# Mixture of experts over tokens sorted by expert, in place of every expert over every token

## The edit

The routed turns are gone; the four shared turns stay. The tokens are taken in two halves of 8 batches. For each half the kernel works out, for each of the two experts that a token has chosen, the row of a table in which the expert's tokens lie together, padded to whole blocks of 128 rows: at most 23 blocks per half. A row's place is the expert's first block plus the rank of the token among those of the expert; ranks and counts come from products with a triangular matrix. GpSimd scatters the normed rows into that table in DRAM by indirect transfers (16 per half, each of 128 rows of 512 bytes). Groups of up to four blocks are read back, transposed, and put through the expert of their block: TensorE loads the expert's offset into a register and adds it to the weights' address. A block has four up pieces of 128x128, four Gelus with biases from a table by block, two passes on VectorE, and 12 down products. Outputs are stored in DRAM in sorted order, gathered back by indirect transfers (8 per chunk) and added with the routing weights. Chunks 0 and 1 are then updated, normed and projected after the last block; chunks 2 and 3 at steps 9 and 20 of the next attention, whose steps for the queries of chunks 2 and 3, and the matching key steps and writes, are later by 8 or less. The first two score units are in the attention itself again. All buffers that the query stacks use are zeroed once, not three times.

```diff
-TURNS = [(SHARED, c) for c in range(NC)] + [(e, c) for c in range(NC) for e in range(SHARED)]
+TURNS = [(SHARED, c) for c in range(NC)]
+EXPERTS_OF = 2
+HALF = NB // 2
+BLOCKS = (EXPERTS_OF * HALF * P + SHARED * (P - 1)) // P
+GROUPS = [(h, i, min(4, BLOCKS - i)) for h in range(2) for i in range(0, BLOCKS, 4)]
+RING = 3
+LEAD = 3
+BIAS_AT = (4, 9, 14, 19)
...
+            def scatter(h):
+                for b in range(HALF * h, HALF * (h + 1)):
+                    for k in range(EXPERTS_OF):
+                        pool.indirect_dma_start(xsort[h], bass.IndirectOffsetOnAxis(IDX[:, k, b:b + 1], 0),
+                                                sorted_input(b), None).then_inc(scattered[h], 16)
+            def gather(c):
+                h = c // 2
+                for at in range(2):
+                    pool.wait_ge(y_put[at], 16 + 16 * 3 * (h + 1))
+                for i in range(BC):
+                    for k in range(EXPERTS_OF):
+                        b = BC * c + i
+                        pool.indirect_dma_start(gathered_rows(c, k)[:, P * i:P * (i + 1)], None, ysort[h],
+                                                bass.IndirectOffsetOnAxis(IDX[:, k, b:b + 1], 0)).then_inc(y_in[c], 16)
+            pool.wait_ge(route, 3)
+            scatter(0)
+            scatter(1)
+            gather(0)
+            gather(1)
+            gather(2)
+            first_stacks(1)
+            gather(3)
...
+                def ranks():
+                    pe.wait_ge(route, 2)
...
+                def expert_of(weights, i, e):
+                    return weights[:, P * i:NE * CT][:, bass.ds(e, P)]
+                def sorted_up(j):
+                    q, i = group_of(j)
+                    e = pe.value_load(ETAB[0:1, j:j + 1], min_val=0, max_val=SHARED * CT)
+                    pe.wait_ge(xt_lo[1], NC + q + 1)
+                    pe.wait_ge(gelu_done, NI * NC + max(j - RING + 1, 0))
+                    tok = slice(P * i, P * (i + 1))
+                    for n in range(NI):
+                        mm = product3(bank[j % RING][:, P * n:P * (n + 1)], expert_of(UPF, n, e), expert_of(ULF, n, e),
+                                      XST[:, q % RING, 0, tok], XST[:, q % RING, 1, tok])
+                    mm.then_inc(up_mm, 1)
+                    return e
+                def sorted_down(j, e):
+                    pe.wait_ge(split_done, NI * NC + j + 1)
...
+                    for n in range(NI):
+                        w = slice(P * n, P * (n + 1))
+                        mm = product3(bank[4 + q % 2][:, P * i:P * (i + 1)], GSH[:, j % RING, w], GSL[:, j % RING, w],
+                                      expert_of(DNF, n, e), expert_of(DLF, n, e), start=n == 0, stop=n == NI - 1)
+                    mm.then_inc(dn_mm, 1)
+                expert_transposes(3, bank[6])
+                logits()
+                up(1)
+                ranks()
                 for n in range(LAST + 1):
-                    if n < LAST:
+                    if 1 <= n < LAST:
                         up(n + 1)
...
                     down(n)
...
+                pe.wait_ge(gelu_done, NI * NC)
+                keep_awake(24, bank[0])
+                pe.wait_ge(route, 4)
+                sorted_transposes(0)
+                e = {0: sorted_up(0)}
+                for j in range(2 * BLOCKS):
+                    q = group_from(j + LEAD)
+                    if q is not None:
+                        sorted_transposes(q)
+                    if j + 1 < 2 * BLOCKS:
+                        e[j + 1] = sorted_up(j + 1)
+                    sorted_down(j, e.pop(j))
...
+                for c in range(2):
+                    transposes(1, c, bank[6])
...
+                    queries(1, c, bank[7])
...
+                def sorted_gelu(j):
+                    act.wait_ge(up_mm, NI * NC + j + 1)
+                    act.wait_ge(split_done, NI * NC + max(j - RING + 1, 0))
+                    for i in range(NI):
+                        w = slice(P * i, P * (i + 1))
+                        ins = act.activation(GS[:, j % RING, w], bank[j % RING][:, w], ACT.Gelu, bias=BT[:, j, i:i + 1],
+                                             scale=BT[:, j, NI:NI + 1])
+                    ins.then_inc(gelu_done, 1)
...
+            def gathered(c):
+                dve.wait_ge(y_in[c], 16 * EXPERTS_OF * BC)
+                acc = expert_sum(c)
+                for k in range(EXPERTS_OF):
+                    for i in range(BC):
+                        cols, b = slice(P * i, P * (i + 1)), BC * c + i
+                        ins = dve.scalar_tensor_tensor(out=acc[:, cols], in0=gathered_rows(c, k)[:, cols], scalar=WK[:, k, b:b + 1],
+                                                       in1=acc[:, cols], op0=ALU.mult, op1=ALU.add)
+                    order(ins)
...
+                def sorted_split(j):
+                    dve.wait_ge(gelu_done, NI * NC + j + 1)
...
+                    order(dve.tensor_scalar(GSH[:, at, :], GS[:, at, :], BT[:, j, NI + 1:NI + 2], None, ALU.mult))
+                    low(dve, GSL[:, at, :], GS[:, at, :], BT[:, j, NI + 1:NI + 2], GSH[:, at, :]).then_inc(split_done, 1)
...
                 lo_part(1, 3, bank[6])
+                router_logits()
+                choose(0)
+                choose(1)
+                positions()
+                block_tables()
                 split(0)
+                split(1)
+                combine(0)
+                routing_weights()
...
+                for c in range(2):
+                    gathered(c)
+                    expert_update(c)
+                    chunk_stats(c)
+                    inverse_root(MV, slice(BC * c, BC * (c + 1)))
+                    for b in range(BC * c, BC * (c + 1)):
+                        normed(1, b)
+                    lo_part(2, c, bank[6])
+                    query_lo(1, c)
```

More of the change, by code:

```diff
@@ L270, in flamingo @@
         R12 = sb("R12", [P, 2, NB])
+        TRI = sb("TRI", [P, 2, P], F16)
+        KEY = sb("KEY", [P, EXPERTS_OF, NB, SHARED])
+        M16 = sb("M16", [P, NB, SHARED], F16)
+        WK = sb("WK", [P, EXPERTS_OF, NB])
+        IDX = sb("IDX", [P, EXPERTS_OF, NB], U32)
+        CNT = sb("CNT", [P, 2, SHARED], I32)
+        PS = sb("PS", [P, 2, 2, 4 + SHARED])
+        ETAB = sb("ETAB", [P, 2 * BLOCKS], I32)
+        BT = sb("BT", [P, 2 * BLOCKS, NI + 2])
         MKH = sb("MKH", [NB, 2, P], F16)
@@ L288, in flamingo, with sorted_input, shared_sum, expert_sum @@
         GL = region(15360, 2048, F16).rearrange("p (s i t) -> p s i t", s=2, i=NI)
-        ACC = region(17408, 2048).rearrange("p (b h) -> p b h", b=NB)
+        UPF, ULF, DNF, DLF = (region(2304 * i, 2304, F16) for i in range(4))
+        GS = region(9216, 1536).rearrange("p (s t) -> p s t", s=RING)
+        GSH = region(10752, 768, F16).rearrange("p (s t) -> p s t", s=RING)
+        GSL = region(11520, 768, F16).rearrange("p (s t) -> p s t", s=RING)
+        XST = region(12288, 1536, F16).rearrange("p (s k t) -> p s k t", s=RING, k=2)
+        YS = region(13824, 1024).rearrange("p (s t) -> p s t", s=2)
+        XS = region(14848, 1536).rearrange("p (s t) -> p s t", s=RING)
+        PRV = PR[:].rearrange("p s t -> p (s t)")
+        T9 = PRV[:, 1104:1518].rearrange("p (h j e) -> p h j e", h=2, e=NE)
+        EB = PRV[:, 1518:1886].rearrange("p (h j e) -> p h j e", h=2, e=SHARED)
+        def sorted_input(b):
+            at = 18432 + P * b if b < HALF else 17408 + P * (b - HALF)
+            return region(at, P)
+        def shared_sum(c):
+            return PR[:, c, :]
+        def expert_sum(c):
+            return PR[:, c, :] if c < 2 else region(16384 + CT * (c - 2), CT)
+        def gathered_rows(c, k):
+            if c == 0:
+                return XT32[:, 512 + 1024 * k:1024 + 1024 * k]
+            return region((18432, 9216, 10240)[c - 1] + CT * k, CT)
         UPRAW = region(9216, 4608).rearrange("p (e i) -> p e i", e=NE)
@@ L440, in stack_keys, with load_group, store_group, sorted_rows @@
                 sp.dma_start(SK[:, slot, :].rearrange("p (g t) -> p g t", g=NG), k).then_inc(stack_in[slot], 16)
+            def load_group(q):
+                h, first, size = GROUPS[q]
+                sp.wait_ge(scattered[h], 16 * EXPERTS_OF * HALF)
+                if q < RING:
+                    sp.wait_ge(dn_mm, NC)
+                else:
+                    sp.wait_ge(xt_mm[1], NC + q - RING + 1)
+                rows = xsort[h][P * first:P * (first + size)]
+                sp.dma_start(XS[:, q % RING, 0:P * size].rearrange("p (i d) -> p i d", i=size),
+                             rows.rearrange("(i p) d -> p i d", p=P)).then_inc(sort_in[q % RING], 16)
+            def store_group(q):
+                h, first, size = GROUPS[q]
+                sp.wait_ge(y_cp, q + 1)
+                rows = ysort[h][P * first:P * (first + size)]
+                sp.dma_start(rows.rearrange("(i p) d -> p i d", p=P),
```

(137 more changed lines are left out.)

243 lines of the change are left out of this document (118 added, 125 removed).

## What the kernel has to compute

```python
def _L0_ffn_ref(x, gate_w, bias, up_w, up_b, down_w, down_b, sw_up, sb_up, sw_down, sb_down):
    xf = x.reshape(-1, h)                                  # H = 128, I = 512, E = 8, K = 2
    scores = jax.nn.sigmoid(xf @ gate_w + bias)
    top_scores, top_idx = jax.lax.top_k(scores, K)
    top_scores = top_scores / (jnp.sum(top_scores, axis=-1, keepdims=True) + 1e-06)
    w = jnp.zeros((T, E)).at[jnp.arange(T)[:, None], top_idx].add(top_scores)
    up = jnp.einsum('th,ehi->tei', xf, up_w) + up_b
    hact = jax.nn.gelu(up, approximate=False)
    eo = jnp.einsum('tei,eih->teh', hact, down_w) + down_b
    combined = jnp.einsum('teh,te->th', eo * 0.1, w)
    shared = (jax.nn.gelu(xf @ sw_up + sb_up, approximate=False) @ sw_down + sb_down) * 0.1
    out = shared + combined
    return out / (jnp.max(jnp.abs(out), axis=-1, keepdims=True) + 1e-06)

x = x + jnp.tanh(g_xattn[0]) * _L0_xattn_ref(_layernorm(x), ...)
x = x + jnp.tanh(g_ffn[0]) * _L0_ffn_ref(_layernorm(x), ...)
x = x + jnp.tanh(g_xattn[1]) * _L1_xattn_ref(_layernorm(x), ...)
```

## The kernel as it stood

| | before |
|---|---|
| device time, median of 3 | 848.34 us (847.66 to 849.76) |
| the profiled execution | 849.29 us, span 847.5 us |
| busy: TensorE, VectorE, ScalarE, GpSimd | 676.5, 667.8, 535.3, 248.1 us |
| granted TensorE clock, mean over the span | 0.941 of full speed |

### Its profile

How to read it: one execution, slowest core, us unless ns; L and a number is a source line. 1 busy time by engine, 2 the same in 40 slices (tenths; PEclk the granted TensorE clock), 3 DMA queues, 4 the chain that set the end, 5 groups by cost and what they waited for, 6 DMA issues and landing times. The chain is left out here.

```text
span 847.5 us, 22579 instructions
## 1 busy us (share of the span) xinstructions
PE 676.5 (80%) x8680; PEld 516.4 (61%) x8680; DVE 667.8 (79%) x1741; ACT 535.3 (63%) x943; POOL 248.1 (29%) x324
## 2 busy tenths in 40 slices
PE   0488899699999999969978877999979307588782
PEld 0366687467777776758867666888864106266661
DVE  5898876887788898888797386766768997778977
ACT  2355687699999999926755650666555444166670
POOL 4641186200000020012378262433412300334433
PEclk9999999999999999999999998999998758789995
DMA  6486320100000101023320102233110000223201
GB/s 244 129 252 190 97 78 3 26 2 2 2 1 2 33 14 33 2 101 85 83 77 15 26 19 57 66 87 82 29 27 1 0 0 12 64 60 73 54 4 50
DMA packets 90716, 46.21 MB, mean 55 GB/s; under 512 B 72809, under 2 KB 87570, under 8 KB 90226
## 3 DMA queue, kind: packets, MB, share of 16 engines
q1 hardware_dynamic: 83874, 38.22, 16.2%
q0 software_dynamic: 6736, 6.55, 2.8%
HBM read 30.80 MB, written 16.65 MB: 56 GB/s over the span
## 5 line engine op out<-in xcount | busy, mean ns | idle before, releaser
L1315 ACT ACTIVATE PR<-bank 128x512 f32<-128x512 f32 x256 | 151.4, 593 | 119.7 <-PE bank L828 63.5
L1695 DVE TENSOR_REDUCE NM<-bank 128x4 f32<-128x512 f32 x256 | 172.6, 678 | 25.3 <-PE bank L755 23.5
L826 PE MATMUL bank<-SQ,SK 128*128 128x128 f16 x1024 | 132.3, 221 | 0.2 <-ACT PR L1315 0.2
L755 PE MATMUL bank<-SK,SQ 128*128 128x128 f16 x1024 | 112.7, 225 | 23.8 <-DVE NM L1695 15.1
L146 DVE SCALAR_TENSOR_TENSOR REGION<-REGION,HS 128x512 f16<-128x512 f32 x144 | 104.5, 762 | 29.5 <-ACT REGION L1359 28.6
L1352 ACT ACTIVATE REGION<-bank,EXPERTS 128x512 f32<-128x512 f32 x144 | 108.3, 779 | 5.9 <-PE bank L698 5.0
L755 PEld LDWEIGHTS bank<-SK,SQ 128*128 128x128 f16 x1024 | 81.9, 102 | 44.9 <-DVE NM L1695 16.4
L654 POOL DMA_DIRECT2D SQ<-NMR x128 | 69.7, 546 | 129.2 <-DVE NMR L146 119.4
L696 PE MATMUL bank<-REGION 128*128 128x128 f16 x576 | 98.4, 219 | 4.4 <-DVE REGION L146 4.2
L1359 ACT ACTIVATE REGION<-REGION,EXPERTS 128x512 f16<-128x512 f32 x144 | 100.4, 727 | 0.0
L698 PE MATMUL bank<-REGION 128*128 128x128 f16 x576 | 98.3, 219 | 0.0
(11 more groups left out here) (320 smaller groups left out, 1578.5 us busy)
## 6 DMA issues: line engine op xcount, KB each, us to landing
SK<-kscr SPq DMA_DIRECT2D x64, 128.0 KB, 2.6
SQ<-qscr SPq DMA_DIRECT2D x224, 32.0 KB, 2.3
kscr<-PJH SPq DMA_DIRECT2D x32, 128.0 KB, 2.2
qscr<-PJH SPq DMA_DIRECT2D x32, 128.0 KB, 2.1
REGION<-up_w_in SPq DMA_DIRECT2D x3, 768.0 KB, 6.5
REGION<-down_w_in SPq DMA_DIRECT2D x3, 768.0 KB, 7.0
kscr<-PJL SPq DMA_DIRECT2D x16, 128.0 KB, 2.3
qscr<-PJL SPq DMA_DIRECT2D x16, 128.0 KB, 2.2
```

The lines of the kernel that those rows point to most:

```text
L755: mm = pe.matmul(dst[:, cols], SQ[:, slot, j, cols], SK[:, slot, cols], start=L != 2, stop=True)
L826: mm = pe.matmul(dst[:, cols], SK[:, slot, cols], SQ[:, slot, j, cols], start=L != 2, stop=L in NEAR)
L1315: act.activation(PR[:, m % 4, :], bank[2 + m % 2][:], ACT.Exp, scale=float(DK) ** -0.5).then_inc(exp_done, 1)
L1695: ins = dve.tensor_reduce(to, bank[n % 2][:].rearrange("p (g t) -> p g t", g=NG), AX.X, ALU.max, negate=True)
```

## Timing with the edit

Slower: a run takes 4.9% more time than it did.

| | before | after |
|---|---|---|
| device time, median of 4 | 848.5 us | 889.5 us |
| ratio to before, 95% interval | | 1.049 (1.046 to 1.052) |
| span of the profiled execution | 847.5 us | 888.5 us |
| busy: TensorE, VectorE, ScalarE, GpSimd | 676.5, 667.8, 535.3, 248.1 us | 635.8, 627.2, 452.3, 306.2 us |

The kernel became 41 us slower, though TensorE, VectorE and ScalarE are each busy 41 to 83 us less. The stretches that answer to the earlier trace rows are these (start:end, length, each engine's busy time, granted clock, DMA share, GB/s). They are the front with the four shared turns, the 46 blocks, the tail of chunks 0 and 1, and the next attention to its last exponential.

The account below looks back on a forecast made before the run. TensorE and ScalarE were both taken to bound the expert stage. Removing 180 us of routed turns, less 85, 16, 6, 26, 14 and 3 us of new work, saved 30 us: 818 us, 8 times in 10 between 793 and 852.

Parts of the forecast that it names:

- 46 blocks: Routed part of the expert stage: 46 blocks of 128 rows replace 32 routed turns of 180 us and make 85 us.
- tail of chunks 0 and 1: After the last block: two chunks summed, updated, normed and projected with no expert work beside them, 26 us instead of overlap.
- the price of a block of 128 rows: Block stretch: ScalarE's four Gelus at 0.35 to 0.45 us and a quarter of two evacuations, some 1.85 us per block.
- four shared turns and front, from the old first Gelu: Before the blocks: shared turns 22 us, VectorE's serial operations 16 us, scatter, landing and reading back sticking out about 6 us.
- longer next attention: Next attention: the other two chunks move into it, 14 us, and its first two units move too, 3 us.
- the stage before: Old expert stage: 36 turns of about 5.6 us, the 32 routed ones 180 us, all on the path.
- The step that failed: Within a block: TensorE's 24 narrow products and VectorE's two passes stay below ScalarE's some 1.85 us.
- The strongest rival in the prediction: Blocks: register-addressed weights stretch TensorE to 2.6 us a block, 120 us instead of 85; about 865 us in all; slower 0.16.
- Its other half: Scatters and gathers, in the strongest way to a slower time: indirect transfers take 2 us each, adding another 12 us.
- VectorE's serial work: Before the first shared turn can finish: some 35 dependent small operations at about 0.29 us and four larger ones, 16 us.

## Afterwards

### Why the prediction was wrong

The forecast was 818 us, 30 us less than before; the kernel took 889.5 us, 41 us more. The main cause is the price of a block of 128 rows: 3.07 us where 1.85 was assumed, 141.4 us for 46 blocks instead of 85. That is 56 of the 71 us by which the forecast missed. TensorE's stream of register instructions sets this price, and behind it the short lead of the up products: with weights at fixed addresses and a second block started ahead a block took 2.25 us and the kernel 853.9 us, 36 us less.

| term | forecast | measured |
|---|---|---|
| four shared turns and front, from the old first Gelu | 22 + 16 + 6 us | 9.8 + 50.5 = 60.3 us |
| 46 blocks | 85 us | 141.4 us |
| tail of chunks 0 and 1 | 26 us | 32.1 us |
| longer next attention | 14 + 3 us | 12.5 us |
| sum | 172 us | 246.3 us |
| the stage before | 180 + 22 us | 204.3 us |

The new stage thus takes 42.0 us more than the old one, and behind the next attention the kernel is 1.0 us faster.

- **The step that failed: the prediction let TensorE's 24 narrow products of a block stay below ScalarE's 1.85 us.** ScalarE's own estimate was near: four Gelus of 128x128 take 1.51 us, and a quarter of two evacuations of 0.59 us makes it 1.80 us. VectorE's 0.49 + 0.75 us and a quarter of 0.69 us are below it. But weights whose address depends on the data put a register load and 16 additions per block among TensorE's instructions, for which the sum had no term. TensorE's stream alone then takes 2.98 us a block, as measured with a second block started ahead, where TensorE waits 0.8 us for VectorE in 100 us (224 to 324 us). With weights at fixed addresses and nothing else changed the kernel took 865.8 us and a block 2.54 us. With the load kept and 14 of the additions gone it took 870.9 us and 2.61 us. The 14 additions are thus worth 21.5 us of the block stretch, 33 ns each; the load with the other two is worth 3.1 us once they are gone.
- With fixed addresses, 12 products take 0.62 us from first to last start at a granted clock of 1.00, 56 ns apart (0.96 us with registers, at a clock of 1.00 too). The Trainium skill, "TensorE: Matmul & The Clock Gate", section "Wait — 56ns, not 53.3ns?", states 55.6 ns for back-to-back products of 128 columns at the full clock. The trace agrees where the addresses are fixed; with register additions between the products they start 87 ns apart on average.
- **The second part of a block's price is the short lead, a wait that the prediction's overlap left out.** A block's way is up product, 1.5 us of Gelus, 1.25 us on VectorE, down product, and only one block is started ahead. Running two ahead alone changed nothing that can be told in the kernel's time (888.0 us), as TensorE's stream took 2.98 us a block by itself. On top of fixed addresses it brought another 12 us, to 853.9 us. That kernel, which no longer chooses experts by the data, is still 0.7% slower than the one before. The two together account for 38 us of the block stretch; 19 us over the forecast of 85 are left. ScalarE's waits for TensorE's transposes, where a group of up to four blocks begins, come to 18.7 us there, and the sum had no term for them; that they are the cause of what is left was not tried.
- **The strongest rival in the prediction named the right mechanism, at too small a price.** It had register addresses stretch TensorE's stream to 2.6 us a block, and 865 us in all; the stream came to 2.98 us, a block to 3.07 and the kernel to 889.5. Its other half, indirect transfers of 2 us each, did not happen: one of 128 rows takes GpSimd 0.96 us (median) and 0.30 us to the next, and the gathers for chunks 0 and 1 ran under the blocks.
- **The front was under-sized by 16 us.** The first shared Gelu starts at 170.5 us instead of 160.7, and these 9.8 us had no term in the sum: 2.6 us were lost in the attention before, and ScalarE now casts the fourth chunk's rows ahead of that Gelu. VectorE's serial work was sized about right: it goes through choices, places and tables from 171.6 to 189.9 us in order, 18.3 us where 16 were forecast. But TensorE waits 15.1 us meanwhile, in the end for the low halves that come behind the tables. From 180 to 200 us its granted clock is 0.57, near the lower of its two levels (1.2 and 2.4 GHz), and the first down product takes 4.9 us at 107 ns a product (the second 2.7 us). Behind the last shared turn the reading back of the first blocks waits for the buffers that this turn used (212.8 us), and the first block Gelu follows 8.2 us later. With the 9 us of tables put behind the first two turns' low halves the front was 3 us shorter, which the kernel's time (888.0 us) does not show: the work stayed in VectorE's queue, ahead of the third turn.
- **The tail** of chunks 0 and 1 is a chain through VectorE, which is busy for 20.9 of the 32.1 us: some 15 us for a chunk rather than 13, with TensorE's granted clock at 0.53. The longer attention was forecast 4.5 us too high. Behind that attention the kernels hardly differ (373.5 us against 374.5).
- Right was that the old stage cost 5.6 us a turn and that all of it goes; wrong was to price the new one by the busy time of one engine. TensorE's busy time in the whole kernel fell by 41 us while the kernel became 41 us slower.

### What to carry over

Here, work saved by choosing operands by the data was paid for again in the engine's instruction stream: count the register instructions per product, at the 33 ns of this case against products of 56 ns, before counting products. Small blocks also need more of them in flight: one ahead was enough for pieces of 512 columns, where a turn takes 5.6 us and TensorE was busy 187 of 189 us, but not for blocks whose way through the other engines is as long as TensorE's share. Where two waits lie on top of each other, take both away in one run as well as each alone: the lead alone showed nothing, and with fixed addresses 12 us.

### What the runs showed that was not expected

- Each register addition among the products was worth 33 ns of the block stretch (21.5 us over 644 of them). The gap of 0.81 us ahead of a block, where a register is loaded, mostly went with the additions, though the load was kept: of 38.9 us without a releaser 5.5 us were left, and taking out the load too gave 3.1 us over 46 blocks.
- A Gelu on a quarter of the columns takes 456 ns against 779 ns; four back to back take 1.51 us.
- Indirect transfers of 128 rows of 512 bytes hold GpSimd for 0.95 to 0.96 us and land 2.3 to 2.5 us after issue (medians), whether they scatter or gather; single scatters held it for up to 2.7 us.
- In the changed kernel and in all five variants TensorE waits 5.1 to 6.7 us in the first attention for a transfer of queries, while the tables are filled with zeros; the kernel before has no such wait. Where that fill is placed was not varied.
